# Reading x by whole rows and keeping the scan planes in step order, in a state-space layer followed by eight experts

### What does this kernel compute?

```python
z  = layernorm(x)                                # no weights
xn = layernorm(z) * ln_w + ln_b
a_hat = fft(gamma * tanh(xn @ Wa.T + Wa_b)); a_hat *= sigmoid(2 * (1 - max(abs(a_hat), 1e-8)))
u_hat = fft(xn @ WB.T + WB_b)
h_hat[t] = a_hat[t] * h_hat[t-1] + u_hat[t]      # associative scan over 512 tokens, 32 states
y  = real(ifft(h_hat)) @ WC.T + WC_b + D_skip * z
x1 = x + layernorm(y)
t  = rmsnorm(layernorm(x1)) * norm_scale         # then 8 experts, top 2 by gate
out = x1 + layernorm(layernorm(x1) + sum_e w_e * mlp_e(t))
```

### What was edited?

x is read once into XL with four consecutive tokens on each partition (token 4p + l is XL[p, l]), and once more, behind the weights, in the old layout X for the residual. Normalisation and skip work on XL. The projections write their columns in step order (l outside, chunk inside). The skip term, which now has its tokens in another order than Y, goes to Y through selection products with `unfold`: 16 products of 32 rows in the place of 4 products with the identity. `hid` is written over `lin`.

```diff
-THIRD = {"idft": 2 * P, "wc": D, ...
+THIRD = {"fold": NS, "idft": 2 * P, "wc": D, ...      # fold = np.tile(np.eye(NS), (TT, 1))
...
-        ones = sb("ones", [1, P])
+        ones = sb("ones", [P, P])
+        XL = sb("XL", [P, L, D])
+        unfold = sb("unfold", [P, L, P + 1])
-        hid = sb("hid", [P, NE, HB, T])
+        hid = lin
...
-            for i in range(PAIRS):
-                sp.dma_start(X[:, tiles(i), :], x[pair_cols(i), :].rearrange(by_tile, p=P)).then_inc(x_in[i], 16)
+            sp.dma_start(XL[:], x.rearrange("(p l) d -> p l d", l=L)).then_inc(xl_in, 16)
             sp.dma_start(first_s[:], first).then_inc(first_in, 16)
...
             sp.dma_start(w2_s[:], w2).then_inc(w2_in, 16)
+            sp.dma_start(X[:], x.rearrange(by_tile, p=P)).then_inc(x_in, 16)
             sp.dma_start(b2_s[:], b2).then_inc(b2_in, 16)
...
-            centre_last(0, Z, X, 1)
+            centre_last(0, Z, XL, 1)
...
-            act.activation(S[:, 0:2, :, :], bank[:, UHAT, 0:2 * P].rearrange("p (r c l) -> p r l c", r=2, l=L),
+            act.activation(S[:, 0:2, :, :], bank[:, UHAT, 0:2 * P].rearrange("p (r l c) -> p r l c", r=2, l=L),
...
+            act.wait_ge(unfold_set, 1)
+            act.activation(unfold[:, :, 0:P - L + 1:L], fold.rearrange("p (o c) -> p o c", o=1).to_broadcast([P, L, C]),
+                           ACT.Identity).then_inc(unfold_done, 1)
             act.activation(minus[:], ident, ACT.Identity, scale=-1.0).then_inc(minus_set, 1)
...
+            dve.memset(unfold[:], 0.0).then_inc(unfold_set, 1)
+            dve.wait_ge(xl_in, 16)
             for i in range(PAIRS):
-                dve.wait_ge(x_in[i], 16)
-                stats(0, i, lambda j: X[:, j, :])
+                stats(0, i, lambda j: XL[:, j, :])
...
-                    norm(Z[:, j, :], X[:, j, :], 0, 1, j).then_inc(z_done, 1)
+                    norm(Z[:, j, :], XL[:, j, :], 0, 1, j).then_inc(z_done, 1)
...
-                loose(norm(skip[:, j, :], X[:, j, :], 0, 0, j))
+                loose(norm(skip[:, j, :], XL[:, j, :], 0, 0, j))
...
-            ahat_l = ahat[:].rearrange("p r (c l) -> p r l c", l=L)
-            gate_l = gate[:].rearrange("p (o c l) -> p o l c", o=1, l=L)
+            ahat_l = ahat[:].rearrange("p r (l c) -> p r l c", l=L)
+            gate_l = gate[:].rearrange("p (o l c) -> p o l c", o=1, l=L)
...
+            dve.wait_ge(x_in, 16)
             for j in range(PT):
                 first_sum(j)
...
-            def project(k, to):
+            def project(k, to, steps):
+                width = (steps.stop - steps.start) * C
                 for q in range(TT):
-                    if k == 0 and q != 1:
-                        pe.wait_ge(xn0_done if q == 0 else xn1_done if q == 2 else xn2_done, 1)
-                    last = pe.matmul(bank[q * NS:(q + 1) * NS, to, 0:P], wab[:, k, :], xnT[:, q * P:(q + 1) * P],
-                                     start=True, stop=True)
-                last.then_inc(proj_done, 1)
-            project(0, PA)
-            project(1, PU)
+                    tokens = xnT[:].rearrange("d (l p) -> d l p", l=L)[:, steps, q * NS:(q + 1) * NS]
+                    last = pe.matmul(bank[q * NS:(q + 1) * NS, to, steps.start * C:steps.start * C + width], wab[:, k, :],
+                                     tokens, start=True, stop=True)
+                if steps.stop == L:
+                    last.then_inc(proj_done, 1)
+            pe.wait_ge(xn0_done, 1)
+            project(0, PA, slice(0, PT))
+            pe.wait_ge(xn1_done, 1)
+            pe.wait_ge(xn2_done, 1)
+            project(0, PA, slice(PT, L))
+            project(1, PU, slice(0, L))
...
+            for j in range(TT):
+                row = slice(j * NS, j * NS + 1)
+                pe.matmul(tile_of(Y, j), ones[row, :], rows[row, 1, :], start=True, stop=False)
             pe.wait_ge(skip_done, 1)
-            for j in range(TT):
-                pe.matmul(tile_of(Y, j), ident, skip[:, j, :], start=True, stop=False)
-                pe.matmul(tile_of(Y, j), ones[:], rows[0:1, 1, :], start=False, stop=False)
+            pe.wait_ge(unfold_done, 1)
+            flat = unfold[:].rearrange("p l m -> p (l m)")
+            for l in range(L):
+                for q in range(TT):
+                    part_ = slice(q * NS, (q + 1) * NS)
+                    pe.matmul(tile_of(Y, q), flat[part_, l * P:(l + 1) * P], skip[part_, l, :], start=False, stop=False)
```

More of the change, by code:

```diff
@@ L34 @@
 SECOND = {"dft": 2 * P}
-THIRD = {"idft": 2 * P, "wc": D, "rows": 2 * D, "gate_w": NE, "gate_b": NE, "iota": NE,
+THIRD = {"fold": NS, "idft": 2 * P, "wc": D, "rows": 2 * D, "gate_w": NE, "gate_b": NE, "iota": NE,
          "b1": NE * 2 * HB}
@@ L50, in shape_constants @@
         idft[rows, 0, bins], idft[rows, 1, bins] = twice * cos, -twice * sin
-    return {"ident": np.eye(P), "dft": dft, "idft": idft, "iota": np.tile(np.arange(NE), (P, 1))}
+    return {"fold": np.tile(np.eye(NS), (TT, 1)), "ident": np.eye(P), "dft": dft, "idft": idft, "iota": np.tile(np.arange(NE), (P, 1))}
 def build(nc, x, first, second, third, w1, w2, b2, out):
@@ L81, in build @@
         dft = part(second_s, SECOND, "dft").rearrange("p (r m) -> p r m", r=2)
+        fold = part(third_s, THIRD, "fold")
         idft = part(third_s, THIRD, "idft").rearrange("p (r m) -> p r m", r=2)
@@ L107, in build @@
         idle = sb("idle", [P, 512], BF16)
+        XL = sb("XL", [P, L, D])
         X = sb("X", [P, TT, D])
-        Z = sb("Z", [P, TT, D])
-        skip = sb("skip", [P, TT, D])
+        unfold = sb("unfold", [P, L, P + 1])
+        Z = sb("Z", [P, L, D])
+        skip = sb("skip", [P, L, D])
         X1u = sb("X1u", [P, TT, D])
@@ L166, in build @@
         lin = sb("lin", [P, NE, HB, T])
-        hid = sb("hid", [P, NE, HB, T])
-        x_in = [sem(f"x_in{i}") for i in range(2)]
+        hid = lin
+        xl_in = sem("xl_in")
+        x_in = sem("x_in")
+        unfold_set = sem("unfold_set")
+        unfold_done = sem("unfold_done")
         first_in = sem("first_in")
@@ L851, in _ @@
             keep_warm(WARM[0])
-            pe.wait_ge(x_in[1], 16)
+            pe.wait_ge(xl_in, 16)
             keep_warm(AFTER_X, Y[0])
```

### What does the profiler show before the change?

The page is one execution under the profiler, slowest core; times in us unless marked ns, Lnnn a source line. Parts: engine busy times, 40 slices in busy tenths (PEclk is TensorE's granted clock), DMA queues, the critical chain, the costliest instruction groups (busy, mean ns, idle before and its releaser), DMA issues.

```text
span 76.4 us, 1231 instructions; the slowest of 8 cores (75.2 to 76.4 us)
## 1 busy us (share of the span) xinstructions
PE 67.9 (89%) x392; PEld 48.9 (64%) x394; DVE 59.6 (78%) x229; ACT 42.7 (56%) x74; POOL 11.9 (16%) x25
## 2 busy tenths in 40 slices
PE   3997899998974999899999999999999999999600
PEld 1332664764410824498888877888889999999500
DVE  2457398999989599590999999953998998899960
ACT  6107789809499003689699999489995000030130
POOL 3039800000000074400560000000000000030150
PEclk9999999999999659999999999999999999999999
DMA  0779899980000000000000000000000000000202
GB/s 4 158 161 200 161 360 275 422 336 22 9 0 0 0 0 0 0 0 4 0 0 0 0 0 9 0 0 0 4 0 0 0 0 9 0 0 1 67 0 69
DMA packets 2278, 4.34 MB, mean 57 GB/s; under 512 B 216, under 2 KB 1504, under 8 KB 2144
## 3 DMA queue, kind: packets, MB, share of 16 engines
q1 hardware_dynamic: 2272, 4.26, 19.2%
HBM read 4.00 MB, written 0.26 MB: 56 GB/s over the span
## 4 chain that ended last, share of the span: by engine, by line
PE 61%; DVE 19%; ACT 5%; DMA 5%; issue 3%; POOL 2%; POOLq 1%; SPq 1%; ACTq 0%
PE bank L980 18%; PE bank L956 10%; PE bank L957 10%; PE bank L961 10%; DMA X<-in_x 5%; PE bank L848 4%; PE bank L905 3%; PE bank L915 2%; ACT L404 2%; PE bank L1030 1%; DVE q L608 1%; PE bank L868 1%; DVE q L610 1%; POOL rs L329 1%; PE bank L1014 1%
## 5 line engine op out<-in xcount | busy, mean ns | idle before, releaser
L848 PE MATMUL bank<-idle 128*128 128x512 bf16 x46 | 13.2, 430 | 1.7 <-DVE idle L523 1.2
L980 PEld LDWEIGHTS bank<-w_s,hid 128*128 128x128 f32 x128 | 14.4, 192 | 0.1
L980 PE MATMUL bank<-w_s,hid 128*128 128x128 f32 x128 | 14.5, 275 | 0.0
L956 PE MATMUL bank<-tT_hi,w_hi 128*128 128x512 f32 (+1 forms) x34 | 13.2, 392 | 0.2 <-ACT tT_hi L441 0.2
L957 PE MATMUL bank<-tT_hi,w_lo 128*128 128x512 f32 (+1 forms) x34 | 12.9, 381 | 0.0
L961 PE MATMUL bank<-tT_lo,w_hi 128*128 128x512 f32 (+1 forms) x34 | 12.6, 381 | 0.0
L458 ACT ACTIVATE glu<-bank,b1g 128x512 f32<-128x512 f32 x16 | 10.9, 689 | 2.3 <-PE bank L961 2.2
L452 ACT ACTIVATE lin<-bank,b1l 128x512 f32<-128x512 f32 x16 | 10.9, 689 | 0.1
L848 PEld LDWEIGHTS bank<-idle 128*128 128x128 bf16 x48 | 4.8, 109 | 9.7 <-issue 3.4
L770 DVE SCALAR_TENSOR_TENSOR acc<-bank,wts,acc 128x128 f32<-128x128 f32 x32 | 9.9, 345 | 1.1
L755 DVE SCALAR_TENSOR_TENSOR hid<-glu,lin 128x1024 f32<-128x1024 f32 (+1 forms) x9 | 9.9, 1105 | 0.8
(11 more groups left out here) (137 smaller groups left out, 87.9 us busy)
## 6 DMA issues: line engine op xcount, KB each, us to landing
w_s<-in_w SPq DMA_DIRECT2D x4, 512.0 KB, 9.4
w_s<-in_w SPq DMA_DIRECT2D x1, 1024.0 KB, 12.1
third_s<-in_third SPq DMA_DIRECT2D x1, 348.0 KB, 5.2
X<-in_x SPq DMA_DIRECT2D x2, 128.0 KB, 2.9
second_s<-in_second SPq DMA_DIRECT2D x1, 128.0 KB, 4.3
out<-fin SPq DMA_DIRECT2D x1, 128.0 KB, 1.9
out<-fin SPq DMA_DIRECT2D x2, 64.0 KB, 1.6
first_s<-in_first SPq DMA_DIRECT2D x1, 99.0 KB, 3.7
```

The source lines that it names most:

```text
L848: pe.matmul(bank[:, to, :], idle[:, 0:P], idle[:], start=True, stop=True)
L956: pe.matmul(dst, w1_hi[:, e, c], tT_hi[:, t], start=True, stop=False)
L980: return pe.matmul(to, hid[:, e, h, j * P:(j + 1) * P], w2_s[:, e, h * D:(h + 1) * D], start=(h == 0), stop=(h == HB - 1))
```

### How long did it take before?

| what | us |
|---|---|
| time, median of 3 runs (lowest, highest) | 78.55 (78.49, 78.80) |
| the profiled execution's own time | 78.21 |
| its span on the slowest core (cores: 75.2 to 76.4) | 76.4 |
| first product of the experts starts | 32.46 |
| second layers, TensorE | 57.63 to 71.04 |

### What was expected?

Until the experts at 32.5 us the kernel is a dependent chain started by the landing of x, then TensorE without a gap. Terms 0.5 - 0.15 + 0.25 = 0.6 us gained give 77.95 us, range 77.4 to 78.5.

### What happened to the run time?

The kernel now needs 0.64% less time.

| | before | after |
|---|---|---|
| time, us | 78.54 (median of 4) | 78.07, 78.10 |
| ratio, 95% interval | | 0.9936, 0.9906 to 0.9965 |
| the profiled execution's own time | 78.21 | 78.07 |
| span of its slowest core | 76.4 | 76.3 |
| first product of the experts, slowest core | 32.46 | 32.18 |

The time fell by about 0.5 us in the first series, but the profiled spans by only 0.1.

A forecast was written before the change was run, and what follows sets the result against it.

The forecast's parts named there:

- three terms of the sum: Earlier landing of x, 0.5 us gained; a projection cut by steps, 0.15 lost; gate products read in a row, 0.25 gained.
- That the landing of x starts the chain, and a shift of the reciprocal root moves the end by as much: Start to experts at 32.5 us: each step waits for the one before; experts are gapless TensorE, so root shifts reach the end.
- x lands at 3.2 to 3.6 us and the second root starts at 5.05 to 5.45: 0.5 us gained: Load of x: one 256 KB transfer in 2 KB pieces moves the second root from 5.75; 0.3 to 0.7 us gained.
- The a projection, cut by steps, loses 0.15 us: After the last normalised tile: four short matmuls follow instead of one, 0.15 us lost.
- Planes in step order give 0.25 us: Gate products: read in a row, 0.42 us against 0.62 with stride, and a little on the next; 0.25 us gained.
- The rest is off the path, hid over lin changes no wait: Skip sum, second load of x, memset and fold copy are off the path; hid in lin's place changes no wait.
- The sum, 0.6 us: Whole kernel: 0.5 - 0.15 + 0.25 = 0.6 us gained, 77.95 us.
- the one within 0.5%: Whole kernel's time: the outcome within 0.5%, chance 0.26, beside 0.68 faster and 0.06 slower.
- The way to no gain: late landing and a fall of the clock near H: Transfer lands only at 3.9; granted clock of 0.56 also holds while H is multiplied or experts begin: 78.8 us.

The follow-up runs named there:

- second series: The changed kernel run once more with no edit, 12 runs against the kernel before: ratio 0.996 (0.9937 to 0.9982), 78.11 us.

### Why was the prediction right in its range and not in its reasons?

The time of 78.1 us lies in the range forecast, and that is luck: of the three terms of the sum only one came out, and what lowered the time is not among them. The main cause of the measured gain is that the cores end closer together. Over the timed runs the mean core took 75.97 us before and 75.94 after, the slowest 76.52 and 76.30; the time is that of the slowest, so 0.19 of its 0.22 us are a smaller gap between the two (0.55 to 0.36 us, standard error of the difference 0.06). One transfer for x in place of two gives the smaller gap: reading x in one transfer, with everything else as before, took the gap from 0.60 to 0.43 (0.06) and left the mean core where it was (+0.05), although that kernel's own time, 0.9987 of before (0.9961 to 1.0013), can't be told from no change. The changed kernel without its step order had 0.37; the kernels with two transfers that ran ten times or more had 0.54 to 0.61. (One transfer is not enough by itself: TensorE multiplies idle data 14 times ahead of its first transpose, and with four of these idle products taken out, the clock of TensorE became uneven instead, and the gap was 0.57.) In the traces the second pair of statistics starts anywhere from 3.62 to 4.97 us over the cores before, and from 4.36 to 4.78 after. That this is how the one transfer works fits the timed runs, and no run shows it by itself: in the traces of before, of the changed kernel and of x in one transfer by tiles, a mean granted clock of 0.974 to 0.979 marks the cores whose clock falls after H, and over the timed runs the spans of such cores have a standard deviation of 0.45 us before, 0.17 in the changed kernel and 0.13 with x in one transfer by tiles.

Point by point:

- **That the landing of x starts the chain, and a shift of the reciprocal root moves the end by as much.** Right from tanh on: before, every core ends 67.3 to 67.4 us after its tanh starts, or 67.9 where the clock fell after H. Wrong from x to tanh. The transposes of Z stand in TensorE's queue behind 14 idle products, and on five of the eight cores of before they start right behind these and not when Z comes. Core 0 and core 2 of before had x within 0.05 us of each other (4.39 and 4.44):

```profile
1.18 6.02 PE L848 MATMUL bank<-idle 128*128 128x512 bf16 x14 [1.18 <-DVE idle L523]
7.03 0.38 PE L842 MATMUL bank<-first_s,Z 128*128 128x128 f32 x2
```

```profile
1.18 4.59 PE L848 MATMUL bank<-idle 128*128 128x512 bf16 x14 [1.18 <-DVE idle L523]
6.09 0.41 PE L842 MATMUL bank<-first_s,Z 128*128 128x128 f32 x2 [0.32 <-DVE Z L512]
```

  The forecast read one core, the slowest of one trace, on which TensorE did wait for Z, and took it for all. With x in two half-row transfers the second statistics started 0.7 us earlier than in the changed kernel, and the mean core ended only 0.27 us further below before.
- **x lands at 3.2 to 3.6 us and the second root starts at 5.05 to 5.45: 0.5 us gained.** This step failed. x landed at 3.55 to 3.97 us on the eight cores, 3.79 on average, and on the slowest core the second root started at 5.76, where it was (5.75); over the cores it is 0.15 us later than before. That nothing overlaps the landing any more was seen and priced rightly (1.85 us forecast, 1.82 measured); the landing was forecast 0.4 us too early. By the count of the first 128 KB, 0.82 us of transfer at 160 GB/s and 1.44 us besides, a landing at 3.2 to 3.6 asks for 183 to 255 GB/s, and 3.79 is what 162 gives (estimates). The engines did move 221 GB/s in the slice from 1.91 to 3.82 us, but that is 0.42 MB and x has 0.26: the loads queued behind x share it. Whether they delay x was not tried. The tanh starts at 8.40 us on average over the cores before and at 8.46 over the two traces after.
- **The a projection, cut by steps, loses 0.15 us.** Not so: from the last tile of Z to tanh the chain took 1.36 us before and 1.32 after, and from the last copied tile to tanh 0.50 and 0.52. Two of the four steps are projected while the last tile is copied, and the four short products behind it start within 0.02 us of one another (8.141 to 8.161 on core 4), so that four cost about what one did. All in one go after the last tile, and reading with a step of 128 elements, tile to tanh took 1.69.
- **Planes in step order give 0.25 us.** Right: 0.29, from 3.36 to 3.07 us. What the forecast did not see is that this gain needs the new load: with the old load TensorE has to read with a step of four elements, the same stretch before tanh takes 1.72 us in place of 1.36, and the time was 1.0007 of before. Without the step order the new load was 0.6% slower than the kernel before.
- **The rest is off the path, hid over lin changes no wait.** No wait changed, but the new tensors moved tT_hi, tT_lo, glu and lin to other places, and the first layers went from 25.01 to 25.18 us on every core. Moving only these tensors by 32 and by 96 bytes gave 25.09 and 24.67, so place alone can make such a difference; whether hid over lin has a part in the 0.17 was not tried. Another 0.07 us goes between H and X1, where the wait for the second load of x was added; this too was only seen, not tried.
- **The sum, 0.6 us.** Measured 0.5 in the first series, of two runs after, and 0.2 to 0.3 in the second, of 12 (ratio 0.996; the mean time fell from 78.32 to 78.09 us). By the second series the outcome is the one within 0.5%, to which the forecast gave 0.26. On the mean core the terms nearly cancel: tanh +0.06, planes -0.29, H to X1 +0.07, first layers +0.17. What is left of the gain comes by a term (evenness) that the forecast does not contain.
- **The way to no gain: late landing and a fall of the clock near H.** Both are there, and did not stop it. The fall after H costs 0.5 us on the cores that have it and never reached the experts. It did become more frequent, as the forecast feared: 3 of 8 cores in the trace after against 2 of 8 before, and by the granted clock of the timed runs (0.974 to 0.979) 32% of the cores in the second series against 17% in all runs of before, which is less than 0.1 us on the mean core (an estimate). The timeline of core 4 and core 6 of the changed kernel, H on VectorE and the first product of the experts:

```profile
24.16 0.61 DVE L682 TENSOR_TENSOR H<-m 128x128 f32<-128x128 f32 x2
...
32.18 0.36 PE L978 MATMUL bank<-tT_hi,w_hi 128*128 128x256 f32 x1 [0.34 <-ACT tT_hi L450]
```

```profile
24.10 0.61 DVE L682 TENSOR_TENSOR H<-m 128x128 f32<-128x128 f32 x2
...
31.61 0.35 PE L978 MATMUL bank<-tT_hi,w_hi 128*128 128x256 f32 x1
```

The granted clock was 0.55 from 24.9 to 28.6 us on the first and 1.00 on the second; they had H within 0.06 us of each other and their first product 0.57 apart. Such falls, and the 14 idle products at half clock that hold the first transpose until 7.13 us on a core whose clock rises late, set the slowest core in the traces after. Restoring the overlap of x with its statistics took 0.27 us off the mean core and nothing measurable off the time (0.9962 of before, against 0.996): in its trace the slowest core is one that had x early and waited for the 14 idle products.

### What carries over to other kernels?

Where the time is that of the slowest core, read a step on all cores before pricing it, and look on each for what it waits for: here five of eight waited for idle products in TensorE's queue and not for x. The spread of a step counts as much as its mean, and one transfer in place of two was worth more by its evenness than by its landing. Price a new layout together with how each engine reads it, since step order gained 0.29 us on VectorE and lost as much on TensorE as long as that had to read with a stride. When a change adds tensors, compare the stretches that it should not touch; a stretch that grows by the same 0.17 us on all cores may be a sign that tensors have moved.

### What did the hardware show that I had not expected?

- The place in SBUF of tT and of what is allocated behind it, the experts' moving operands and outputs among it, changes the time of the same 102 products: 25.18, 25.09 and 24.67 us for the stretch with 0, 32 and 96 bytes put in front.
- TensorE reading its moving operand (f32, 128 columns) with a step: one pass took 406 ns both with a step of four elements and with one of 128, against 272 to 283 ns in a row.
- The clock's first rise comes at another time on each core: under one and the same kernel six of the 14 idle products took 1.46 us on one core and all 14 took 0.43 us apiece on another. The Trainium skill ("TensorE: Matmul & The Clock Gate", What's actually happening) says that the same kernel measures 6, 11 or 14 cold products from run to run; this trace has such a spread over the cores of one run, all 14 on one and six or seven on another. The same section puts the penalty under 1% of a typical span and advises against fitting to a count; here the late rise cost one core 0.64 us of 76.3, 0.8%, which agrees, and is three times what the change took off the slowest core (0.22 us).
- Fewer idle products made it worse: without four of them two cores of eight stayed at half clock up to 14 us, three more fell back to it at about 8 us, and the kernel took 1.0031 of before in place of 0.996.
